# Fold of the weight pairs ahead of the first tail, and a new order of VectorE's work at the start of a group, in a three-layer decoder kernel

## What was changed

It touches the order only; every operation stays. (1) The folds of the head pairs are spread over the states of the prologue as 1 after state 11, 2 after 13, 2 after 14 and 3 after 15. Before, they were 1, 1, 2, 2 after states 11 to 14, and the last two stood behind `tail_yt` on TensorE and around `normed` on ScalarE. (2) VectorE does the whole softplus series and the masks of group 1 ahead of `tail_ln(0)`, and dt and u of group 1 ahead of `hq_lo(0)`. (3) At the start of a group VectorE does the layernorm of group g + 2 first, then the state of group g + 1, and then the rope products of head pair 0; before, group 0 began with the products, and the layernorm came behind the state (and behind the final add in group 1).

```diff
-FOLD_P = {11: 1, 12: 1, 13: 2, 14: 2}
-FOLD_LAST = range(HP - 2, HP)
-assert sum(FOLD_Q) == H and sum(FOLD_P.values()) + len(FOLD_LAST) == HP
+FOLD_P = {11: 1, 13: 2, 14: 2, 15: 3}
+assert sum(FOLD_Q) == H and sum(FOLD_P.values()) == HP
@@ ScalarE
                 for p in pairs_at(n):
                     fold_pair(p)
-            fold_pair(FOLD_LAST[0])
             normed(1, 0, x1, xn2)
-            fold_pair(FOLD_LAST[1])
             tail_hq(0)
             keys(0)
@@ VectorE
             times_c(0, NS - 1)
             tail_rest(0)
-            front_series(1, 0)
+            for part_ in range(3):
+                front_series(1, part_)
+            front_masks(1)
             tail_ln(0)
-            front_series(1, 1)
-            front_series(1, 2)
-            front_masks(1)
-            hq_lo(0)
             front_dt(1)
             front_out(1)
+            hq_lo(0)
...
             def body(g, ahead, further):
-                if g == 0:
-                    products(g, 0)
+                if further:
+                    front_ln(g + 2)
                 for n in states(PRE, ahead):
                     unit(g + 1, n)
+                products(g, 0)
                 if g:
-                    products(g, 0)
                     final_add(g - 1)
-                if further:
-                    front_ln(g + 2)
                 for n in states(PRE_TOO, ahead):
                     unit(g + 1, n)
@@ TensorE
             tail_yt(0)
-            for p in FOLD_LAST:
-                fold_pair(p)
             tail_x2t(0)
```

## The computation

```python
x = x + ssm(layernorm(x))        # causal conv of 4 taps, silu, dt = softplus(...), 16 states:
                                 #   h = exp(dt*A) * h + max(dt*B*xc, 1e-38);  y = sum_n C*h + D*xc
x = x + xattn(layernorm(x), ctx) # 16 heads, latent keys and values of 64, rope, softmax, Wo
x = x + ffn(layernorm(x))        # 8 experts of 176, top 2 by sigmoid, and one shared expert
```

## Baseline

| | before |
|---|---|
| time, median of 3 (lowest to highest) | 1011.23 us (1010.08 to 1014.43) |
| profiled execution, its own time | 1011.23 us |
| its span | 1009.2 us |
| TensorE busy | 851.4 us, 84% |
| VectorE busy | 762.6 us, 76% |
| ScalarE busy | 469.7 us, 47% |
| GpSimd busy | 313.6 us, 31% |
| VectorE busy in 340 to 560 us (scan of group 2 beside attention and FFN of group 1) | 190.4 of 220 us |
| VectorE busy in 800 to 1010 us (group 3, no scan left) | 80.0 of 210 us |
| granted TensorE clock, 140 to 171 us | 0.50 |
| granted TensorE clock, whole span | 0.92 |

### Profiler output for the unedited kernel

The page is one execution under the profiler, slowest core; times in us unless marked ns, Lnnn a source line. Parts: engine busy times, 40 slices in busy tenths (PEclk is TensorE's granted clock), DMA queues, the critical chain, the costliest instruction groups (busy, mean ns, idle before and its releaser), DMA issues. The chain is left out here.

```text
span 1009.2 us, 12016 instructions
## 1 busy us (share of the span) xinstructions
PE 851.4 (84%) x4156; PEld 587.9 (58%) x4156; DVE 762.6 (76%) x1005; ACT 469.7 (47%) x1177; POOL 313.6 (31%) x195
## 2 busy tenths in 40 slices
PE   0368887699997779899987879999977798999898
PEld 0154356355575558465675657665755584667786
DVE  4699998988979997888979997799578844342532
ACT  3565684355645454356725524444354422443221
POOL 4023331123221672133313661233216720000132
PEclk9669975899998899999997999999988999999899
DMA  9035951111102323311103324211032233110341
GB/s 306 5 125 219 338 213 32 64 63 43 52 1 75 98 84 136 94 64 53 43 1 100 104 72 130 92 70 57 1 99 76 82 115 113 66 45 19 100 146 52
DMA packets 43996, 92.00 MB, mean 91 GB/s; under 512 B 8032, under 2 KB 19552, under 8 KB 43328
## 3 DMA queue, kind: packets, MB, share of 16 engines
q1 hardware_dynamic: 43936, 91.23, 26.7%
HBM read 76.02 MB, written 15.20 MB: 90 GB/s over the span
## 5 line engine op out<-in xcount | busy, mean ns | idle before, releaser
L1378 PE MATMUL bank<-x_hi,w_hl 128*128 128x512 f32 x752 | 268.8, 420 | 22.5 <-DVE region L1210 11.8
L552 POOL TENSOR_TENSOR y<-y,h 128x1024 f32<-128x1024 f32 x62 | 152.5, 2460 | 188.2 <-DVE h L1127 187.6
L1378 PEld LDWEIGHTS bank<-x_hi,w_hl 128*128 128x128 f32 x752 | 145.7, 194 | 63.8 <-issue 33.4
L1127 DVE TENSOR_TENSOR_SCAN h<-da,v 128x1024 f32<-128x1024 f32 x64 | 155.3, 2427 | 5.9
L1378 PE MATMUL bank<-x_lo,w_hl 128*128 128x512 f32 x376 | 150.9, 401 | 0.0
L617 ACT ACTIVATE region<-bank 128x512 f32<-128x512 f32 x116 | 69.1, 597 | 171.6 <-PE bank L1510 113.4
L565 POOL TENSOR_TENSOR region<-region 128x512 f32<-128x512 f32 x52 | 84.8, 1632 | 177.3 <-ACT region L617 143.2
L1183 DVE TENSOR_TENSOR region<-bank,rope_q 128x1024 f32<-128x1024 f32 x96 | 115.3, 1220 | 26.0 <-PE bank L1378 23.5
L1510 PE MATMUL bank<-region,n_mat 128*64 128x512 f32 x512 | 122.7, 623 | 11.7 <-ACT region L749 8.3
L749 ACT ACTIVATE region<-bank,sm_s 128x64 f32<-128x64 f32 x256 | 76.2, 323 | 58.7 <-DVE sm_s L1195 58.7
L1636 PE MATMUL bank<-w,region 128*128 128x256 f32 x416 | 100.9, 390 | 0.0
(11 more groups left out here) (185 smaller groups left out, 1258.1 us busy)
## 6 DMA issues: line engine op xcount, KB each, us to landing
w_hl<-w_split SPq DMA_DIRECT2D x52, 512.0 KB, 3.9
w_hl<-w_split SPq DMA_DIRECT2D x32, 768.0 KB, 4.3
w<-in_w SPq DMA_DIRECT2D x52, 128.0 KB, 2.2
w_split<-w_hl SPq DMA_DIRECT2D x8, 768.0 KB, 3.3
x<-in_w SPq DMA_DIRECT2D x13, 256.0 KB, 9.3
x_raw<-in_x SPq DMA_DIRECT2D x4, 512.0 KB, 5.0
region<-in_wq SPq DMA_DIRECT2D x1, 2048.0 KB, 9.6
w_split<-x_hi SPq DMA_DIRECT2D x4, 512.0 KB, 6.0
```

The source lines that it names most:

```text
L552: nc.gpsimd.tensor_tensor(y[:, :, :], y[:, :, :], h[:, n % SLOTS], ALU.add).then_inc(s["y_add"], 1)
L1127: steps.link(V.tensor_tensor_scan(h[:, n % SLOTS].rearrange("p k t -> p (k t)"), da[:, n % 2].rearrange("p k t -> p (k t)"), v[:, :, :].re ...
L1378: last = mm(b, l, r, start=i_ == 0, stop=i_ == len(pairs) - 1)
```

## Forecast, written ahead of the run

Before the first softmax maximum VectorE is nearly always busy, so its idle time counts. A prologue loss of 2.5 us less 1.0 us gained in group 1 gives 1.5 us: 1012.7 us, 8 times in 10 within 1008.0 to 1017.0 us.

## On the chip

Run time went up by 1.0%.

| | before | after |
|---|---|---|
| time, median of 5 (lowest to highest) | 1011.23 us (1009.64 to 1014.43) | 1020.91 us (1019.82 to 1026.07) |
| ratio, 95% interval | | 1.0102 (1.0081 to 1.0124) |
| span of the profiled execution | 1009.2 us | 1019.0 us |
| VectorE busy | 762.6 us | 761.2 us |
| TensorE busy | 851.4 us | 858.9 us |

The kernel became 1.0% slower, where 1012.7 us was forecast. VectorE's work is the same, so the 9.8 us of span are waits. TensorE's busy time grew by 7.5 us with the same matmuls: more of them ran at the lower clock.

The account below looks back on a forecast made before the run.

Parts of the forecast that it names:

- The folds ahead of the transposes: End of the prologue: three folds delay transposed y to 170.3 us, VectorE waits about 2.8 us; loss taken as 2.5 us.
- The layernorm of group 3 moved ahead in group 1: Start of group 1: it fills VectorE waits of 0.74 and 1.06 us, softmax maximum up to 1.7 us earlier.
- The term of -1 us for group 1: Start of group 1: up to 1.7 us gained from filled VectorE waits, about 1 us left after TensorE's later queries.
- The final add behind the layernorm: Start of group 1: TensorE's next queries end later, leaving about 1 us of a gain of up to 1.7 us.
- The way to end slower: Group 0's latent queries and scores: 1.2 GHz more often, 3 to 4 us atop 3.4 us, about 1017.5 us; slower 0.18.

## Afterwards

### Why the prediction was right in the prologue and wrong at the start of group 1

The main cause of the slowdown is a load that VectorE came to wait for: moved to the head of VectorE's work in group 1, the layernorm of group 3 waited 4.45 us for its x, and the start of group 1 lost 4.4 us, where a gain of 1 us had been forecast. That is the largest single part of the loss, close to half of the 9.8 us of span; the end of the prologue made 2.6 us (2.5 forecast), and 1.8 us fell in later stages, at which the forecast put nothing.

**The folds ahead of the transposes: right, its size in part by luck.** It was forecast that three folds of 3.86 us in front of the transposes of y would hold these back to 170.3 us, that VectorE would wait about 2.8 us in spite of the work brought forward, and that group 0 would lose 2.5 us, all told. The trace after has transposes that end at 171.1 us, a wait of 3.29 us, 3.8 us lost at the first softmax maximum (3.4 forecast), and 2.6 us by the end of group 0's attention. The size came out partly for another reason than forecast: the 2.5 us allowed for folds at a higher clock, but they ran at 0.50 throughout, and what was regained, 1.2 us, are waits of VectorE on TensorE in head pair 1: 2.64 us of waiting there before, for scores and the next query, are gone, and about 1.4 us of delay came in ahead of them. The folds' new place alone, in the kernel before, costs 7.3 us there (time ratio 1.0093), VectorE's new end of the prologue alone 5.1 us (1.0060), both together 6.5 us (1.0104). The new order of group 0 brings that down to between 2.6 and 3.4 us, because layernorm and scan state then run while TensorE makes the first query; with only the order of groups undone, VectorE waited 2.11 us for that query.

**The layernorm of group 3 moved ahead in group 1: wrong, and it is the main cause of the slowdown.** The forecast was a gain of 1 us: two waits of VectorE, 0.74 and 1.06 us, would be filled (together 1.8 us, which the prediction has as 1.7). They were filled. But the moved layernorm reads x of group 3, and SyncE issues that load at 397.5 us, when VectorE asks for it at 399.0 us. VectorE waited 4.45 us on the DMA; the state, the rope products and the final add, whose own inputs the load has no part in, waited behind it. TensorE's latent queries need the final add, so TensorE idled 7.53 us, its granted clock fell to 0.50, and 16 matmuls that had taken 3.65 us took 6.34 us at 0.57 in the mean. The start of group 1 lost 4.4 us. Three runs show it:

- the new order of groups alone, with the old prologue, waits 3.97 us on the load, loses 3.9 us at the start of group 1 and has a time ratio of 1.0044 (1.0025 to 1.0063);
- the changed kernel with that load issued one tile (some 6 us) earlier has no such wait, and its ratio falls from 1.0102 (1.0081 to 1.0124) to 1.0047 (1.0024 to 1.0071);
- the changed kernel with only this layernorm put back behind the final add has 1.0040 (1.0017 to 1.0063), and its latent queries take 3.65 us again.

By the second of these runs the late load alone is worth about 0.55% of the time, some half of the slowdown; the two intervals leave that figure wide. Undoing the new order in every group gave nothing back: that kernel has 1.0104 (1.0077 to 1.0131). It loses nothing at the start of group 1, but 6.5 us instead of 2.6 us in group 0, where the new order covers the wait for the first query.

In the Trainium skill, the page "PSUM — Partial Sum Buffer" (section "Engine vs sequencer instructions") calls the queues of ScalarE, VectorE and GpSimd strict FIFO. The trace agrees with that rule: the scan state behind the layernorm had its broadcast from TensorE at 399.7 us (matmul start 399.30, 0.38 us) and started at 407.5 us.

**The failed step, in short.** The term of -1 us for group 1, which came out as +4.4 us. It filled VectorE's waits with work, and took it for granted that the work's input was there. In the trace of before the load was no wait at all, because 12.9 us lay between its issue at 394.9 us and its reader at 407.8 us; the move took the reader to the end of the x_lo split, at 396.5 us, about 1.5 us behind the issue.

**The final add behind the layernorm: a cost left too small.** The forecast took 0.7 us off the gain because TensorE's next queries would end later. Even with the load early, the start of group 1 lost 1.0 us and did not gain 1.0 us. The final add frees TensorE's latent queries, and with the layernorm ahead of it TensorE idled 2.98 us instead of 0.94 us, then ran them at a clock of 0.54 in 6.63 us. VectorE is not the only engine whose waits count there.

**The way to end slower: half right.** A lower clock in the latent queries was named, but for group 0, behind the later prologue, where it would have cost 3 to 4 us more. It hit group 1, behind the load. In group 0 the latent queries of the first head pair took 5.04 us, against 5.35 us before; it was the first queries, ahead of them, that ran slower (a clock of 0.72), and the layernorm and the scan state of VectorE covered that.

**What stays open.** A further 1.8 us of the changed kernel's loss falls after the start of group 1, where the order of work is the old one. The forecast put nothing there. Part of it is the clock in the FFN of group 1: in the same 8.8 us of busy time the changed kernel, at 0.83, shows 32 matmuls where the kernel before, at 1.00, shows 41. Windows of 10 us at the same work, first before, then after, then the new order of groups alone:

```profile
567.00:577.00 10.00, 8.85 (x41) 6.82 (x41) 8.08 (x9) 6.55 (x10) 4.29 (x3) 1.00 0.28 82
```

```profile
574.40:584.40 10.00, 8.84 (x32) 6.23 (x33) 7.31 (x9) 4.99 (x7) 3.65 (x2) 0.83 0.23 66
```

```profile
572.50:582.50 10.00, 8.77 (x39) 6.77 (x40) 8.09 (x9) 6.48 (x10) 4.21 (x3) 1.00 0.26 70
```

Between 0.5 and 2.8 us are lost there in the six other traces, with no order that the runs explain: the kernel with only the layernorm put back lost 2.7 us, the one with only the load earlier 0.6 us. One profiled execution of each can't say whether this belongs to the change.

### What to carry to other kernels

Before moving an operation up into a wait, look up when each of its inputs lands, those from DMA above all: a load whose reader comes late shows no wait in the profile, and its slack is the distance from issue to reader. An operation with a late input at the head of an in-order queue holds back all that follows, so a move up goes together with an earlier issue, or not at all. And when one engine's waits are filled, check what another engine was waiting for behind them: here TensorE idled longer and then ran at half its clock.

### What the runs showed of the hardware

Being busy did not bring the clock up during the folds. From 149.3 to 171.1 us of the changed kernel TensorE's matmuls cover every microsecond in the profile, and the granted clock stayed at 0.50, the 1.2 GHz level:

```profile
149.30:171.10 21.80, 21.80 (x110) 16.60 (x109) 18.11 (x16) 8.08 (x36) 2.36 (x1) 0.50 0.00 1
```

Nearly all of these are small matmuls (64x64, 128x256 and 128x128 outputs in float32). In the first queries (128x512) of the kernel before, at 175.6 us, the clock was 1.00, but it wasn't they that raised it: it had stood at 0.50 through the last transposes, outputs of 128x128, and rose in the pause behind them.

```profile
171.00:174.70 3.70, 3.68 (x18) 3.18 (x16) 3.15 (x4) 2.48 (x9) 0.00 (x0) 0.50 0.00 0
174.90:175.60 0.70, 0.00 (x0) 0.00 (x0) 0.70 (x2) 0.70 (x2) 0.00 (x0) 0.99 0.00 0
```

What sets the folds apart is not shown by these runs. The Trainium skill's page "TensorE: Matmul & The Clock Gate" (section "What's actually happening") ties the level to how busy the engine has been recently; the 7.53 us of idle time before the slow latent queries agree with it, these 21.8 us don't, if busy is read as the profile's busy time.

The price of a pause varies, too. After the same idle time, 2.86 and 2.88 us, the latent queries of head pair 1 in group 1 took 5.16 us in the kernel before and 6.59 us with VectorE's new end of the prologue alone:

```profile
421.02 5.16 PE L1510 MATMUL bank<-region,n_mat 128*64 128x512 f32 x16 [2.86 <-ACT region L749]
```

```profile
426.21 6.59 PE L1509 MATMUL bank<-region,n_mat 128*64 128x512 f32 x16 [2.88 <-ACT region L749]
```
